# Causal attention in 64-row TensorE tiles: scores and maxima of two heads side by side, value products in two halves, row maxima taken in pairs

### What does this kernel compute?

```python
x = x + _L0_attn_ref(_layernorm(x), Wq, Wk, Wv, Wo)
x = x + _L0_ffn_ref(_layernorm(x), w1, b1, w2, b2)      # width 1024, relu
# attention, with Q and K rotated (rope):
scores = einsum('bhqd,bhkd->bhqk', Q, K) / sqrt(16)
scores = where(causal_mask, -inf, scores)
out = einsum('bhqk,bhkd->bhqd', softmax(scores), V)
```

### What does the change do?

Maximum operands now lie as the score operands do: heads 0 and 2 in rows 0 to 63, heads 1 and 3 in rows 64 to 127, both `mq` and `mk` with one slot for each pair of heads. Each matmul of scores or maxima contracts over a 64-row slice in place of 112 or 113 rows. `aq` has one slot for each pair in place of one for each head. Maxima are issued in pairs into two neighbouring banks, and in the full steps one VectorE instruction reduces both. The value product of a step is issued in two halves of its queries, between the scores and maxima of the next step. The transpose of the maxima takes two turns of the banks in place of one. The x and attention inputs of stage 3 get buffers of their own.

```diff
-        self.mq = ctx.enter_context(nc.sbuf_tensor("mq", [P, 2, G, S], F16))
-        self.mk = ctx.enter_context(nc.sbuf_tensor("mk", [P, 2, S], F16))
+        self.mq = ctx.enter_context(nc.sbuf_tensor("mq", [P, 2, NP, S], F16))
+        self.mk = ctx.enter_context(nc.sbuf_tensor("mk", [P, 2, NP, S], F16))
-        self.aq = ctx.enter_context(nc.sbuf_tensor("aq", [P, 2, G, S], F16))
-        self.ak = ctx.enter_context(nc.sbuf_tensor("ak", [P, 2, G // 2, S], F16))
+        self.aq = ctx.enter_context(nc.sbuf_tensor("aq", [P, 2, NP, S], F16))
+        self.ak = ctx.enter_context(nc.sbuf_tensor("ak", [P, 2, NP, S], F16))
...
-            def max_tile(p, s, j, use, bank):
+            def max_pair(p, s, pair, use):
                 qt, kc = qtile(s)
                 w = min(CH, (qt + 1) * P - kc * CH)
-                pe.wait_ge(m_read, use + 1)
-                nc.tensor.matmul(ps[:, bank, 0:w], mq[0:MROWS, p, j, qt * P:(qt + 1) * P],
-                                 mk[0:MROWS, p, kc * CH:kc * CH + w], start=True, stop=True).then_inc(m_ready, 1)
+                for jj in range(2):
+                    rows = slice(HROWS * jj, HROWS * (jj + 1))
+                    if is_diagonal(s):
+                        pe.wait_ge(m_read, use + jj + 1)
+                    elif jj == 0:
+                        pe.wait_ge(m_read, use + 2)
+                    nc.tensor.matmul(ps[:, bank_of(use + jj), 0:w], mq[rows, p, pair, qt * P:(qt + 1) * P],
+                                     mk[rows, p, pair, kc * CH:kc * CH + w], start=True, stop=True).then_inc(m_ready, 1)
...
             def score_tile(i, p, s, j):
                 pe.wait_ge(p_done, G + read_before(i, s, j))
-                nc.tensor.matmul(ps[:, s_bank(s, j), q0:CH], ak[0:AROWS, p, j // 2, kb * P:(kb + 1) * P],
-                                 aq[0:AROWS, p, j, c * CH + q0:(c + 1) * CH], start=True, stop=True
+                rows = slice(HROWS * (j % 2), HROWS * (j % 2 + 1))
+                nc.tensor.matmul(ps[:, s_bank(s, j), q0:CH], ak[rows, p, j // 2, kb * P:(kb + 1) * P],
+                                 aq[rows, p, j // 2, c * CH + q0:(c + 1) * CH], start=True, stop=True
...
+            def pv_step(i, p, s, part):
+                half = (CH - q0) // 2
+                cols = slice(q0 + half * part, q0 + half * (part + 1))
                 for j in range(G):
-                    last = nc.tensor.matmul(ps[32 * j:32 * j + 32, O_BANK, q0:CH], v[:, p, kb, j, :],
-                                            prob[:, s % 2, j, q0:CH], start=kb == 0, stop=kb == TPC * (c + 1) - 1)
+                    last = nc.tensor.matmul(ps[32 * j:32 * j + 32, O_BANK, cols], v[:, p, kb, j, :],
+                                            prob[:, s % 2, j, cols], start=kb == 0 and part == 0,
+                                            stop=kb == TPC * (c + 1) - 1 and part == 1)
...
-                    for j in range(G):
-                        score_tile(i, p, s, j)
-                        if not last:
-                            max_tile(1 - p, s, j, m_use(i, s, j), m_bank(p, s, j))
-                    if s > 0:
-                        pv_step(i, p, s - 1)
+                    score_tile(i, p, s, 0)
+                    score_tile(i, p, s, 1)
+                    if not last:
+                        max_pair(1 - p, s, 0, m_use(i, s, 0))
+                    score_tile(i, p, s, 2)
+                    value_step(i, p, s, 0)
+                    score_tile(i, p, s, 3)
+                    if not last:
+                        max_pair(1 - p, s, 1, m_use(i, s, 2))
+                    value_step(i, p, s, 1)
...
-                    nc.vector.tensor_reduce(largest, ps[:, bank, 0:w], AX.X, ALU.max).then_inc(m_read, 1)
+                if not is_diagonal(s):
+                    dve.wait_ge(m_ready, use + 2)
+                    nc.vector.tensor_reduce(part[:, qt // 8, 2 * pair:2 * pair + 2, qt % 8, kc],
+                                            ps[:, bank_of(use):bank_of(use) + 2, 0:w], AX.X, ALU.max).then_inc(m_read, 2)
+                    return
```

More of the change, by code:

```diff
@@ L46 @@
 HROWS = 64
-MROWS = 32 * (G - 1) + DK
-AROWS = HROWS + MAXROW + 1
+NP = G // 2
 STEPS = [(c, kb) for c in range(NC) for kb in range(TPC * (c + 1))]
@@ L77, in load_m @@
     for j in range(G):
-        rows = slice(32 * j, 32 * j + DK)
-        for qk, dst in ((0, ops.mq[rows, p, j]), (1, ops.mk[rows, p])):
+        rows = slice(HROWS * (j % 2), HROWS * (j % 2) + DK)
+        for qk, dst in ((0, ops.mq[rows, p, j // 2]), (1, ops.mk[rows, p, j // 2])):
             src = qk_d[bass.ds(i, 1), 0, qk, DK * j:DK * (j + 1), :].rearrange("a r t -> (a r) t")
@@ L89, in load_a @@
                 rows = slice(HROWS * jj + DK * r, HROWS * jj + DK * (r + 1))
-                dst = ops.ak[rows, p] if qk else ops.aq[rows, p, jj:G:2]
+                dst = (ops.ak if qk else ops.aq)[rows, p]
                 src = qk_d[bass.ds(i, 1), hl, qk].rearrange("a (jp jj r) t -> (a jj) r jp t", jj=2, r=DK)
@@ L125, in __init__ @@
         self.const_in = ctx.enter_context(nc.semaphore("const_in"))
-        self.xin = self.mq[:, 1, 0:2].rearrange("p j s -> p (j s)").bitcast(F32).rearrange(
-            "p (b t d) -> p b t d", b=2, d=D)
-        self.att_hi, self.att_lo = (self.mq[:, 0, j].rearrange("p (b k t) -> p b k t", b=2, t=CH) for j in range(2))
+        self.xin = ctx.enter_context(nc.sbuf_tensor("xin3", [P, 2, TPC, D], F32))
+        self.att_hi = ctx.enter_context(nc.sbuf_tensor("att_hi", [P, 2, KD, CH], F16))
+        self.att_lo = ctx.enter_context(nc.sbuf_tensor("att_lo", [P, 2, KD, CH], F16))
         self.x_in = [ctx.enter_context(nc.semaphore(f"x_in{p}")) for p in range(2)]
@@ L511, in stage2 @@
         y_out = [sem(f"s2_y_out{p}") for p in range(2)]
-        M_BEFORE, M_ITER = UNITS + 1, UNITS + 2
+        ROWS_TILES = 2
+        M_BEFORE, M_ITER = UNITS + ROWS_TILES, UNITS + 2 * ROWS_TILES
         ROWS2_STEP, ROWS1_STEP = CHUNK_START[1] + 1, HALF_STEP + 1
@@ L522, in stage2, with rows_before, first_use, bank_of @@
         ST = G * NS
+        def rows_before(s):
+            return ROWS_TILES * ((s > ROWS2_STEP) + (s > ROWS1_STEP))
         def m_use(i, s, j):
-            return M_BEFORE + i * M_ITER + G * s + j + (s > ROWS2_STEP) + (s > ROWS1_STEP)
+            return M_BEFORE + i * M_ITER + G * s + j + rows_before(s)
         def rows_use(i, half):
             s = (ROWS1_STEP, ROWS2_STEP)[half]
[L531 to L545, removed]
+            return M_BEFORE + i * M_ITER + G * (s + 1) + ROWS_TILES * (half == 0)
         def second_rows_use(i, last):
             return M_BEFORE + i * M_ITER if last else rows_use(i, 1)
-        def second_rows_bank(p, last):
-            return bank_of(p, 0) if last else rows_bank(p, 1)
+        def first_use(s, j):
+            return G * s + j + ROWS_TILES * (s > ROWS1_STEP)
+        def bank_of(use):
+            return M_BANK + use % NM
         def s_bank(s, j):
@@ L579, in rows @@
             def rows(i, p, half, use):
-                sp.wait_ge(m_read, NM + use + 1)
+                sp.wait_ge(m_read, NM + use + ROWS_TILES)
                 for j in range(G):
                     row = HROWS * (j % 2) + MAXROW
-                    sp.dma_start(aq[row:row + 1, p, j, half * S // 2:(half + 1) * S // 2],
+                    sp.dma_start(aq[row:row + 1, p, j // 2, half * S // 2:(half + 1) * S // 2],
                                  nrow[8 * j:8 * j + 8, half, :]).then_inc(rows_in[half], 16)
@@ L611, in iteration @@
                 if last:
-                    sp.wait_ge(m_ready, M_BEFORE + i * M_ITER)
                     for q in range(2):
@@ L625, in _ @@
                 sp.dma_start(dst[:], src.rearrange("(k p) n -> p k n", p=P)).then_inc(w_in, 16)
-            rows(0, 0, 0, M_BEFORE - 1)
+            rows(0, 0, 0, first_use(ROWS1_STEP, G))
             iteration(0, 0, first=True)
@@ L640, in _, with max_rows @@
         def _(pe):
-            def max_tile(p, s, j, use, bank):
+            def max_pair(p, s, pair, use):
                 qt, kc = qtile(s)
                 w = min(CH, (qt + 1) * P - kc * CH)
-                pe.wait_ge(m_read, use + 1)
-                nc.tensor.matmul(ps[:, bank, 0:w], mq[0:MROWS, p, j, qt * P:(qt + 1) * P],
-                                 mk[0:MROWS, p, kc * CH:kc * CH + w], start=True, stop=True).then_inc(m_ready, 1)
-            def max_rows(half, use, bank, qmax_count):
+                for jj in range(2):
[6 more added lines that the diff above has]
+                                     mk[rows, p, pair, kc * CH:kc * CH + w], start=True, stop=True).then_inc(m_ready, 1)
+            def max_rows(half, use, qmax_count):
                 pe.wait_ge(qmax_done, qmax_count)
-                pe.wait_ge(m_read, use + 1)
-                nc.tensor.transpose(ps[0:G * 8, bank, 0:P], qmax[:, half, :], ident[:]).then_inc(m_ready, 1)
+                pe.wait_ge(m_read, use + ROWS_TILES)
```

(110 more changed lines are left out.)

### Where does the old version spend its time?

The page is one execution under the profiler, slowest core; times in us unless marked ns, Lnnn a source line. Parts: engine busy times, 40 slices in busy tenths (PEclk is TensorE's granted clock), DMA queues, the critical chain, the costliest instruction groups (busy, mean ns, idle before and its releaser), DMA issues. The chain is left out here.

```text
span 2348.2 us, 43338 instructions
## 1 busy us (share of the span) xinstructions
PE 2216.7 (94%) x13984; PEld 897.4 (38%) x13984; DVE 1977.1 (84%) x4854; ACT 1460.6 (62%) x3140; POOL 697.8 (30%) x1361
## 2 busy tenths in 40 slices
PE   6776889999999999999999999999999878999999
PEld 3443123333333333333333333333333215767676
DVE  8997989999999999999999999999999305666665
ACT  5663047777777777777777777777777772232322
POOL 8996411222222232231223222132222221101010
PEclk9997579999999999999999999999999998999999
DMA  5668020303032130303302031230303011121210
GB/s 185 220 215 234 21 49 20 59 24 60 15 60 44 34 64 19 60 20 58 60 20 63 15 59 36 43 64 19 60 6 64 6 54 48 58 76 58 70 60 28
DMA packets 131167, 142.55 MB, mean 61 GB/s; under 512 B 13856, under 2 KB 113696, under 8 KB 130720
## 3 DMA queue, kind: packets, MB, share of 16 engines
q1 hardware_dynamic: 130976, 140.24, 23.4%
HBM read 81.20 MB, written 58.72 MB: 60 GB/s over the span
## 5 line engine op out<-in xcount | busy, mean ns | idle before, releaser
L825 ACT ACTIVATE s_prob<-s_ps 128x512 f32<-128x512 f32 (+3 forms) x2560 | 1167.5, 543 | 386.3 <-PE s_ps L660 386.2
L732 DVE TENSOR_REDUCE s_part<-s_ps 128x1 f32<-128x512 f32 x1536 | 946.8, 678 | 60.0 <-PE s_ps L646 56.4
L646 PE MATMUL s_ps<-mk,mq 112*128 112x512 f16 (+3 forms) x2560 | 896.4, 359 | 25.8 <-DVEq L784 17.7
L660 PE MATMUL s_ps<-aq,ak 113*128 113x512 f16 (+3 forms) x2560 | 868.4, 351 | 29.2 <-ACT s_prob L825 14.3
L675 PE MATMUL s_ps<-s_prob,s_v 128*32 128x512 f32 (+3 forms) x5120 | 600.0, 541 | 0.4 <-POOL s_prob L857 0.4
L660 PEld LDWEIGHTS s_ps<-aq,ak 113*128 113x128 f16 x2560 | 244.6, 97 | 706.3 <-ACT s_prob L825 574.5
L728 DVE CUSTOM_DVE_ANT_0 s_ps<-s_ps,mask_sb 128x512 f32<-128x512 f32 (+3 forms) x1024 | 469.8, 522 | 43.0 <-PE s_ps L646 34.6
L857 POOL TENSOR_SCALAR_AFFINE_SELECT s_prob<-s_prob 128x128 f32<-128x128 f32 x1024 | 285.9, 294 | 496.9 <-ACT s_prob L825 479.3
L646 PEld LDWEIGHTS s_ps<-mk,mq 112*128 112x128 f16 x2560 | 252.2, 99 | 233.7 <-DVE s_part L732 46.7
L862 POOL TENSOR_TENSOR s_yt<-s_ot,s_rsum 128x512 f32<-128x512 f32 x64 | 67.1, 1048 | 460.2 <-DVE s_rsum L752 460.2
L675 PEld LDWEIGHTS s_ps<-s_prob,s_v 128*32 128x32 f32 x5120 | 100.7, 108 | 224.9 <-ACT s_prob L825 134.4
(11 more groups left out here) (85 smaller groups left out, 1672.1 us busy)
## 6 DMA issues: line engine op xcount, KB each, us to landing
v_scratch<-s_vst SPq DMA_DIRECT2D x32, 512.0 KB, 3.9
s_v<-v_scratch SPq DMA_DIRECT2D x16, 1024.0 KB, 11.6
aq<-qk_scratch SPq DMA_DIRECT2D x96, 128.0 KB, 4.7
ak<-qk_scratch SPq DMA_DIRECT2D x96, 128.0 KB, 7.3
s_xin<-x SPq DMA_DIRECT2D x16, 512.0 KB, 4.4
qk_scratch<-s_r_lo SPq DMA_DIRECT2D x64, 128.0 KB, 2.3
qk_scratch<-s_r_hi SPq DMA_DIRECT2D x64, 128.0 KB, 2.5
att_scratch<-s_y_lo SPq DMA_DIRECT2D x64, 128.0 KB, 1.9
```

Of the source, the lines that this page charges most:

```text
L646: nc.tensor.matmul(ps[:, bank, 0:w], mq[0:MROWS, p, j, qt * P:(qt + 1) * P], mk[0:MROWS, p, kc * CH:kc * CH + w], start=True, stop=True).t ...
L660: nc.tensor.matmul(ps[:, s_bank(s, j), q0:CH], ak[0:AROWS, p, j // 2, kb * P:(kb + 1) * P], aq[0:AROWS, p, j, c * CH + q0:(c + 1) * CH], s ...
L732: nc.vector.tensor_reduce(largest, ps[:, bank, 0:w], AX.X, ALU.max).then_inc(m_read, 1)
L825: nc.scalar.activation(prob[:, s % 2, j, q0:CH], ps[:, s_bank(s, j), q0:CH], ACT.Exp, scale=1.0 / (SQK * DK ** 0.5)).then_inc(p_done, 1)
```

### How fast was the old version?

| | |
|---|---|
| time, median of 3 (lowest to highest) | 2350.32 us (2350.05 to 2350.65) |
| profiled execution, its own time / span | 2349.89 / 2348.2 us |
| TensorE, VectorE, ScalarE, GpSimd busy | 94%, 84%, 62%, 30% of the span |
| mean granted TensorE clock | 0.968 |
| matmuls of the maxima (L646) | 2560, 896.4 us busy |
| matmuls of the scores (L660) | 2560, 868.4 us busy |
| matmuls of the values (L675) | 5120 records, 600.0 us busy |
| exponentials (L825) | 2560, 1167.5 us busy |
| full maxima (L732) / masked maxima (L728) | 1536, 946.8 us / 1024, 469.8 us busy |

### Did it help?

Change in run time: -5.5%.

The change took the kernel from 2350.49 us to 2217.34 us (medians of four runs each; 2214.2 to 2235.72 us after). The ratio is 0.9448, with a 95% interval from 0.9395 to 0.9501: 133 us, or 5.5%, faster.

What follows compares the result with a forecast made beforehand. TensorE was taken to set the pace before and VectorE after; 23 us less VectorE work with some 20 us idle makes 600 us about 560, so 100 us less over the main part: 2250 us, between 2205 and 2325 us.

Steps and rivals of the forecast that it cites:

- Five slots of matmuls in place of eight, so a full step of TensorE of 2.4 us: TensorE's full step: if matmuls in different halves overlap, five 0.23 us slots replace eight, 0.7 us less before the second switch.
- The second switch to and from the value product costs some 0.2 us: TensorE's full step: a guess that the second switch gives back 0.2 us of the 0.7 us saved.
- If the halves did not overlap: 2440 us: Strongest way to slower (0.14): eight slots stay, 0.2 us more in 24 full steps, part in 16 others, of 16 groups.
- The bound moves to VectorE: Main attention part: TensorE then needs 2.4 us a full step, no longer than VectorE's four maxima, 2.49 us.
- VectorE's work falls from 562 to 539 us: A 600 us stretch of the main part: 285 pairs of reductions each save a fixed part, 23 us together.
- A double reduction saves the fixed part of one, about 0.08 us: VectorE's full reductions: one takes 0.62 us, its 512 columns 0.50 to 0.54 us, the fixed part about 0.08 us.
- the 0.54 us: VectorE's full reduction: upper value for 512 columns (0.50 to 0.54 us), from masked maxima growing 0.125 us from 384 to 512.
- Some 20 us of VectorE's idle time left in each 560 us: Main part: VectorE's 539 us of work plus some 20 us idle make the 600 us stretch about 560, 40 less.
- the 100 us forecast for the main part: Main part of about 1510 us: 40 us less in each 600 us stretch gives 100 us less.
- A lower granted clock, as the milder danger: TensorE: a less busy engine may be granted a lower clock, which would eat part of the gain; no size given.

### Why was the prediction right, and where its sizes were off?

The main cause of the 133 us: before, TensorE alone set the length of a group of four heads, and the change lets its matmuls of scores and maxima run two at a time in the two 64-row halves of the array. With the reductions of VectorE cut to half their columns the old kernel's group stayed at 99.7 us, so VectorE was not on the path; TensorE was 596 us of 600 busy, and ScalarE, 454 us busy, waited for it. With contraction over all rows in the new order (each matmul then sums the two heads of its pair), and nothing else edited, the changed kernel took 2464.87 us in place of 2217.34 us, more than the old kernel. The overlap needs the split value product beside it: with the overlap but the value product in one piece the kernel took 2302.61 us, 51 us less than the old one in the same batch, and the split brought 85 us more. The trace shows the overlap: two score matmuls of 512 columns take 0.39 us together in 64-row slices and 0.60 us over all rows.

The prediction said 2250 us, between 2205 and 2325 us; the time is 2217.34 us, inside the range and 33 us below the forecast.

- **Five slots of matmuls in place of eight, so a full step of TensorE of 2.4 us.** It held: 2.42 us, after 2.85. The page "TensorEngine Tiling (Array Packing)" of the Trainium skill, section "Theoretical Speedup", gives up to 2x for a contraction of at most 64 rows. The trace agrees: pairs that start in the two halves take 0.39 us, as one does.
- **The second switch to and from the value product costs some 0.2 us.** Its size held: with contraction over all rows the full step is 3.08 us with split value products and 2.89 us with them in one piece, 0.19 us. A value product of 512 columns holds the next score back by 1.00 us, each half of 256 by 0.57 us, so 0.14 us of it is there, the rest ahead of the halves: a value product starts 0.30 us after the score or maximum before it, another score 0.22 us. The split also adds four matmuls to a step, and no run separates their fixed cost from that of the switch. Section "Key Properties" of the same page of the Trainium skill says that a change of tiling mode drains TensorE; these gaps agree with it.
- **If the halves did not overlap: 2440 us.** With contraction over all rows it was 2464.87 us, 111 us above the old kernel where 90 us were forecast.
- **What the split is for.** The prediction counted it only as a cost. That is so while TensorE has no room: without the overlapping halves the split cost 69 us. With them it brought 85 us, since the fourth score tile waits for the first one's bank, 0.32 us in the full step that the trace shows, and half a value product fits into that wait. With the value product in one piece the full step was 2.66 us and the kernel took 2302.61 us. The forecast of 2.4 us came out because it priced the order that was written, not because the wait was seen.
- **The bound moves to VectorE.** Half right. It compared TensorE's 2.4 us with the 2.49 us of four single maxima; the two double ones that replace them take 2 x 1.166 = 2.33 us, less than TensorE's 2.42 us. With the full-step reductions cut in half the group was still 89.2 us, so VectorE's load adds 2.4 us to a group of 91.5 us, and the rest stands without it. In 600 us TensorE waited 9.8 us for VectorE and VectorE 10.1 us for TensorE: the two are near balance.
- **VectorE's work falls from 562 to 539 us.** The sum came out: 586.55 / 600 of 91.5 us is 89.5 us, which is 539 us where the old kernel took 600. In part that was luck. With single reductions in the new order VectorE worked 592.32 / 600 of 92.7 us, 91.5 us for a group, and the old kernel 562.02 / 600 of 99.7 us, 93.4 us. So 1.9 of the 3.9 us saved in a group came without double reductions, for instance from single ones of 0.607 us where they had taken 0.616 us.
- **A double reduction saves the fixed part of one, about 0.08 us.** Too large: 1.166 us for a double one and 1.214 us for two single ones in the new order, 0.05 us. The step of 0.125 us for 128 columns that it read gives 0.50 us for 512 columns and a fixed part of 0.12 us; its 0.08 us hangs on the 0.54 us, which no row it read gives. With single reductions the kernel took 2240.12 us, 23 us more.
- **Some 20 us of VectorE's idle time left in each 560 us.** This was the term that was mis-sized: the stretch worth 600 us of the old kernel came to 91.5 / 99.7 x 600 = 551 us, with 12 us idle. The fifteen groups gave 122.6 us in place of the 100 us forecast for the main part. The other 13 us were not in the sum: 6.3 us ahead of the first score, in the pass of maxima alone (VectorE's work there fell from 87.1 to 83.5 us), 4.7 us in the last group, 2.1 us at the seams. The 4.7 us come from the split: with contraction over all rows and split value products that last group took 72.5 us, as long as the 72.2 us with row halves, and 76.9 us in the old kernel.
- **A lower granted clock, as the milder danger.** In the main part it did not come: 1.00 with TensorE 580 us of 600 busy, and 1.00 too with the value product in one piece, where TensorE was 516 us busy. In the pass of maxima, from 227 us to the first score, it was 0.50 in place of 0.56, and that pass was still 6.3 us shorter. In the last group, where no maxima run beside the scores, it fell for a short time (0.91 from 1700 to 1720 us, and 1.00 in the old kernel's last group), and that group was still 4.7 us shorter.

What stays open: with pairs of scores and pairs of maxima, but without overlap or split, a group took 102.7 us, 3.0 us more than with the old alternation (2395.84 us in all). About 1 us of it are waits of the fourth score for its bank in the full steps (an estimate from one step of each); the rest, in the diagonal steps, is not explained. Nor is it known what the split value product costs by the switch alone.

### What carries over to other kernels?

Where TensorE's queue is full of matmuls that contract over at most 64 rows, put them in two row halves and issue them in neighbouring pairs; the pairs may be of different kinds (here a score of one group and a maximum of the next, 0.01 us apart). Then look for the wait that the shorter queue uncovers, above all a ring of banks that the reader frees one by one, and cut the longest instruction group so that a piece of it fits in there. Whether an engine that is 94% busy is a bound is quickly tested: give it less to do, and see whether the other's period moves at all.

### What was not expected of the hardware?

Splitting the value product has two signs, by what stands beside it: 69 us slower where scores and maxima contract over all rows, and 85 us faster where they overlap in row halves, with the same edit.

The runs after are spread wider, 2214.2 to 2235.72 us, than those before, 2350.05 to 2352.88 us. The same holds for every kernel measured here: the four whose matmuls overlap in row halves spread over 13 to 22 us, the four that contract over all rows over 1.5 to 2.8 us. In each kernel of the first kind the longer runs have the lower mean granted clock; those of the changed kernel were 2214.2 us at 0.964, 2214.37 at 0.965, 2220.3 at 0.961 and 2235.72 at 0.952. Part of what can vary is seen in the last group. First a stretch of 20 us from the last group of the kernel before, then two from that of the kernel with single reductions:

```profile
1860.00:1880.00 20.00, 17.09 (x108) 4.07 (x107) 1.68 (x3) 16.82 (x37) 3.54 (x11) 1.00 0.04 14
```
```profile
1740.00:1760.00 20.00, 18.37 (x178) 5.44 (x172) 4.38 (x9) 16.41 (x38) 7.57 (x19) 0.85 0.05 15
...
1780.00:1800.00 20.00, 19.40 (x157) 4.70 (x149) 1.68 (x3) 15.20 (x30) 1.81 (x4) 0.74 0.23 75
```

TensorE was granted 0.85 and 0.74 there, means of its two levels of 1.2 and 2.4 GHz, after stretches without maxima beside the scores; the kernel before held 1.00 from 1840 to 1920 us of its last group, with TensorE 16.8 to 17.4 us of 20 busy. From the mark to the last score, the last group took 77.7 us in this profile against 72.2 us in that of the changed kernel, which has the same work there. In the traces of all four kernels with row halves the clock dips in the last group, and in those of all four with full rows it stays at 1.00 there; one of these has the changed kernel's order, with TensorE 18.8 to 19.8 us of 20 busy. So the dip goes with the row halves and not with the order; why is not shown, nor where the run of 2235.72 us lost its time, as it has no trace.
